# Four layers on a graph: some tiles fetched row by row by SyncE and ScalarE

## The chip, the cores and the metric

One Trainium2 chip, one core. The metric is the device time of one execution in microseconds, the median of several runs. Everything is float32 but for a few helper tables in bfloat16.

## What is computed

Features `x` of 6250 nodes x 256 and 106250 edges, sorted by their destination, go through four layers. Each adds its result to `x` and normalizes: `x = layernorm(x + layer(x))`. Cut to what matters:

```python
# layer 1: attention, 4 heads of 64
alpha = leaky_relu(a_src[src] + a_dst[dst])
ex = exp(alpha - segment_max(alpha, dst)[dst])
out = segment_sum(x_lin[src] * (ex / segment_sum(ex, dst)[dst]), dst)
# layer 2: plain sum, then a perceptron of two matrices
z = (1 + eps) * h + segment_sum(h[src], dst)
# layer 3: two attention layers like the first, one after the other
# layer 4: 16 relations
transformed = einsum('ni,rio->rno', h, weight)
out = segment_sum(transformed[rel_type, src] * norm, dst)
```

In each of the five sums over edges the row of an edge's source has to be fetched from memory, and the sum goes to its destination.

## The kernel before

The edges are cut into 831 tiles of 128 (`TILES`), the nodes into 49 blocks of 128 (`BLOCKS`). A tile whose edges end in two blocks is summed once for each, which makes 879 steps, taken in 59 batches of 15 (`K`, `BATCHES`). A step multiplies the tile's 128 fetched rows on PE with a 128 x 128 matrix of zeros and ones (`onehot`, made by DVE, one column per node of the block), and DVE adds the product from PSUM to the block's sums in SBUF.

Rows are fetched by POOL with one indirect DMA per tile or step: the 128 row numbers stand in a column of an SBUF table, and row i lands in partition i. The program runs stage after stage, with a barrier of all engines between them. Five stages gather:

- `aggregate_attention` (names `a0`, `a2`, `a3`): 879 gathers of rows of 268 values, one per step, into `G` (`sb_a_rows`) of three slots of one batch each. POOL (line 810) may start a batch when the batch three before has been summed up (`summed`). For batch n + 1, DVE and PE work out the maxima and weights while they sum up batch n: DVE needs PE's node scores (line 969) and then all rows of the batch (`rows_in`, before line 974); ScalarE weighs the rows (line 911). SyncE, in a loop of three batches, loads two helper tables for each batch, at lines 828 (`turned01`) and 832 (`marks`). `a0` also writes the first of them.
- `aggregate` (names `a1`, `a4`), the plain passes: 831 gathers of rows of 256 values into a ring of `HOLD` = 57 tiles, in units of three tiles (`TB`), at line 1166. POOL waits before a unit until the sums have freed its places and until the unit four before has arrived. ScalarE only waits for each unit's gathers and then adds 3 to `arrived` (line 1182), for which PE waits. SyncE has nothing to do but two loads at the beginning of `a1`. The table is `node_rows` in `a1` and `relation_rows` in `a4`.

## Time and profile before

| what | us |
|---|---|
| median of three runs | 6835.06 (6828.57 to 6843.2) |
| the profiled execution | 6830.49 |
| its span | 6828.7 |
| first plain pass, POOL's gathers | 1412 to 2458 |
| second attention pass, POOL's gathers | 2676 to 3781 |
| third attention pass, POOL's gathers | 3892 to 4997 |
| last plain pass, POOL's gathers | 5741 to 6782 |

### The profile page before, as it was taken

How to read it: one execution, taken by the hardware profiler on the slowest of the kernel's cores; microseconds unless marked ns; L12 is line 12 of the kernel's file. 1: busy time of each engine (PE TensorE's matmuls, PEld its weight loads, DVE VectorE, ACT ScalarE, POOL GpSimd, SP SyncE). 2: the span in 40 equal slices, each digit the busy share in tenths (PEclk: the TensorE clock that was granted, in tenths of full speed). 3: DMA queues.
4: the chain of work that ended last, by engine and by line, in shares of the span. 5: the costliest groups of instructions: out<-in, count | busy, mean ns of one | idle time of the engine just before them, and what ended most of it. 6: DMA issues, size and time to landing. Idle time of an engine off the chain costs nothing. (4 is left out here: it accounts for less than half of the span.)

```text
span 6828.7 us, 96771 instructions
## 1 busy us (share of the span) xinstructions
PE 4711.4 (69%) x16981; PEld 3317.1 (49%) x16981; DVE 4344.3 (64%) x15040; ACT 3146.0 (46%) x12064; POOL 4138.1 (61%) x4338
## 2 busy tenths in 40 slices
PE   5777777555555555777777677777779997555554
PEld 4444444444333344454444444544468886333342
DVE  4888888755555556777778777777761101555555
ACT  3777777500000015888888577777743332000001
POOL 2777777357777732777777277777720002777775
PEclk8777777777888887777777777777789999878877
DMA  5555555333333312444444444444444444333333
GB/s 163 162 162 162 163 162 161 108 95 105 105 106 105 106 55 78 138 138 139 138 139 139 131 138 137 139 136 137 138 145 159 160 153 131 105 105 105 105 105 115
DMA packets 431718, 883.01 MB, mean 129 GB/s; under 512 B 81617, under 2 KB 262813, under 8 KB 431293
## 3 DMA queue, kind: packets, MB, share of 16 engines
q0 software_dynamic: 207024, 581.79, 30.4%
q1 hardware_dynamic: 217361, 289.49, 12.8%
q10 hardware_dynamic: 6924, 6.92, 0.3%
q8 instruction: 177, 2.90, 0.2%
q14 instruction: 232, 1.90, 0.1%
HBM read 710.63 MB, written 168.96 MB: 129 GB/s over the span
## 5 line engine op out<-in xcount | busy, mean ns | idle before, releaser
L810 POOL DMA_INDIRECT sb_a_rows<-gat_rows,sb_src_rows x2637 | 2518.8, 955 | 1216.4 <-issue 1210.0
L911 ACT ACTIVATE sb_a_rows<-sb_a_rows,sb_a_ex 128x65 f32<-128x65 f32 x10548 | 2546.8, 335 | 5.7
L881 PE MATMUL ps_a_psum<-sb_a_rows,sb_a_onehot 128*128 128x268 f32 x5274 | 2031.2, 534 | 381.9 <-DVE sb_a_onehot L923 210.1
L1197 PE MATMUL ps_a_psum<-sb_a_rows,sb_a_onehot 128*128 x3516 | 1174.6, 489 | 932.9 <-ACTq L1182 610.5
L881 PEld LDWEIGHTS ps_a_psum<-sb_a_rows,sb_a_onehot 128*128 128x128 f32 x5274 | 1246.5, 258 | 920.1 <-DVE sb_a_onehot L923 634.1
L1197 PEld LDWEIGHTS ps_a_psum<-sb_a_rows,sb_a_onehot 128*128 128x128 f32 x3516 | 799.7, 241 | 1307.7 <-issue 1181.3
L1166 POOL DMA_INDIRECT sb_a_rows<-relation_rows,sb_tile_rows x831 | 787.3, 947 | 997.4 <-SPq L1151 744.6
L942 DVE TENSOR_TENSOR sb_sums<-sb_sums,ps_a_psum 128x268 f32 x2460 | 1053.1, 428 | 36.9 <-PE ps_a_psum L881 22.6
L1166 POOL DMA_INDIRECT sb_a_rows<-node_rows,sb_tile_rows x831 | 792.6, 954 | 315.3 <-issue 230.3
L923 DVE TENSOR_SCALAR sb_a_onehot<-sb_iota_f,sb_place 128x128 f32<-128x128 f32 x2637 | 802.1, 305 | 37.4 <-issue 36.0
L1555 PE MATMUL ps_rel_py<-sb_rel_w,sb_rel_xt 128*128 128x256 f32 x3136 | 686.9, 380 | 2.2 <-ACT sb_rel_out L1570 2.2
L854 PE MATMUL ps_a_pnode<-sb_scores,sb_a_turned 128*128 x2655 | 351.6, 192 | 432.3 <-issue 374.2
L1555 PEld LDWEIGHTS ps_rel_py<-sb_rel_w,sb_rel_xt 128*128 128x128 f32 x3136 | 593.4, 190 | 81.5 <-ACT sb_rel_out L1570 2.6
L1211 DVE TENSOR_SCALAR sb_a_onehot<-sb_iota_f,sb_place,sb_edge_w 128x128 f32<-128x128 f32 x879 | 326.4, 372 | 375.8 <-POOLq L1156 198.9
L1225 DVE TENSOR_TENSOR sb_sums<-sb_sums,ps_a_psum 128x256 f32 x879 | 370.5, 422 | 299.5 <-PE ps_a_psum L1197 288.7
L854 PEld LDWEIGHTS ps_a_pnode<-sb_scores,sb_a_turned 128*128 128x128 bf16 x2655 | 265.4, 101 | 593.3 <-issue 525.2
L1225 DVE TENSOR_TENSOR sb_x<-sb_x,ps_a_psum 128x256 f32 x879 | 370.5, 422 | 277.3 <-PE ps_a_psum L1197 273.7
L1730 ACT ACTIVATE sb_mlp_ht<-ps_mlp_pt 128x256 f32<-128x256 f32 x49 | 18.2, 385 | 1083.3 <-PE ps_mlp_pt L1693 1082.2
L556 ACT ACTIVATE sb_end_std<-sb_end_std 128x7 f32<-128x7 f32 x7 | 1.4, 197 | 1061.2 <-DVE sb_end_std L551 1061.2
L1570 ACT ACTIVATE sb_rel_out<-ps_rel_py 128x512 f32<-128x512 f32 x392 | 233.8, 597 | 434.6 <-PE ps_rel_py L1555 434.6
L906 ACT ACTIVATE sb_a_ex<-sb_a_alpha 128x124 f32<-128x124 f32 x177 | 54.3, 307 | 794.5 <-DVE sb_a_alpha L1052 794.5
L1207 DVE TENSOR_SCALAR sb_a_onehot<-sb_iota_f,sb_place 128x128 f32<-128x128 f32 x879 | 265.2, 302 | 182.1 <-issue 116.6
(206 smaller groups left out, 3422.7 us busy)
## 6 DMA issues: line engine op xcount, KB each, us to landing
relation_rows<-sb_rel_out SPq DMA_DIRECT2D x98, 1024.0 KB, 4.4
sb_a_turned<-edge_to_node SPq DMA_DIRECT2D x118, 480.0 KB
sb_a_rows<-gat_rows,sb_src_rows POOLq DMA_INDIRECT x2637
sb_a_places<-places_in_block SPq DMA_DIRECT2D x59, 480.0 KB
edge_to_node<-sb_a_turned SPq DMA_DIRECT2D x59, 480.0 KB
gat_rows<-sb_p_rows SPq DMA_DIRECT2D x21, 938.0 KB, 4.3
sb_f_own_rows<-gat_rows SPq DMA_DIRECT2D x20, 938.0 KB
sb_a_rows<-node_rows,sb_tile_rows POOLq DMA_INDIRECT x831
```

Source lines behind the costliest of these rows:

```text
L810: pool.indirect_dma_start(out=G[:, q % SLOTS, k, :], out_offset=None, in_=g.table, in_offset=bass.IndirectOffsetOnAxis(ap=g.rows[:, q * K ...
L854: last = nc.tensor.matmul(p_node[:, k * 6 * HEADS:(k + 1) * 6 * HEADS], turned01[:, k * P:(k + 1) * P], g.scores[:, bass.ds(blk[k], 1), :, ...
L881: nc.tensor.matmul(p_sum[:, k % OHS, 0:ROW], onehot[:, k % OHS, :], G[:, b, k, :], start=True, stop=True).then_inc(summed, 1)
L911: last = act.activation(part, part, ACT.Copy, scale=ex[:, b, k * HEADS + h:k * HEADS + h + 1])
L923: dve.tensor_scalar(onehot[:, k % OHS, :], g.iota_f[:, :], g.place[:, bass.ds(s, 1)], None, ALU.is_equal)\
L942: dve.tensor_tensor(acc, acc, p_sum[:, k % OHS, 0:ROW], ALU.add)\
L1166: pool.indirect_dma_start(out=G[:, t % HOLD, :], out_offset=None, in_=table, in_offset=bass.IndirectOffsetOnAxis(ap=rows[:, t:t + 1], axis ...
L1197: nc.tensor.matmul(p_sum[:, k % OHS, 0:DIM], onehot[:, k % OHS, :], flat(G[:, bass.ds(slot[k], 1), :]), start=True, stop=True).then_inc(su ...
L1207: dve.tensor_scalar(onehot[:, k % OHS, :], g.iota_f[:, :], g.place[:, bass.ds(s, 1)], None, ALU.is_equal)\
L1211: dve.tensor_scalar(onehot[:, k % OHS, :], g.iota_f[:, :], g.place[:, bass.ds(s, 1)], weights[:, bass.ds(s, 1)], ALU.is_equal, ALU.mult).t ...
L1225: dve.tensor_tensor(acc, acc, p_sum[:, k % OHS, 0:DIM], ALU.add)\
L1555: last = self.nc.tensor.matmul(self.p_y[:, n % self.BANKS, r * DIM:(r + 1) * DIM], self.xT[:, j % 2, f * P:(f + 1) * P], self.w3[:, f, n * ...
```

## The change

A new class `RowFetch` fetches a tile without an indirect DMA. Its engine copies the tile's 128 row numbers into one partition (`indices`), loads them into registers, eight or fewer at a time (`STEP`), issues one DMA of a single row for each into a buffer `held` (`bring`), and when all have landed copies the 128 rows from there to the tile's place in `G` (`put`).

In both plain passes SyncE fetches the 13 tiles 62, 125, ..., 818 with one buffer, each tile in one go once the tile before has arrived. ScalarE fetches the 8 tiles 103, 205, ..., 817, four rows in each unit over 32 units, between its waits for arrivals. POOL leaves these tiles out. The ring has 54 tiles for 57. In the last two attention passes (not in the first) SyncE fetches the last tile of batches 8, 16, ..., 56 with two buffers, 16 rows in each batch, after the load of the marks. SyncE's loop over batches is written out in all three attention passes.

```diff
-HOLD, TB = 57, 3
+TAKEN = range(8, BATCHES - 1, 8)
+BY_SP = range(62, TILES - 12, 63)
+BY_ACT = range(103, TILES - 12, 102)
+HOLD, TB = 54, 3
...
+class RowFetch:
+    STEP = 8
...
+    def indices(self, eng, i, column):
+        eng.dma_start(self.idx[0:1, i % self.bufs, :], self.rows[:, column:column + 1])\
+            .then_inc(self.idx_in[i % self.bufs], 16)
+
+    def bring(self, eng, i, a, z):
+        if a == 0:
+            eng.wait_ge(self.idx_in[i % self.bufs], 16 * (i // self.bufs + 1))
+        for p in range(a, z, self.STEP):
+            n = min(self.STEP, z - p)
+            _, vals = self.nc.values_load_multi_w_load_instructions(
+                self.idx[0:1, i % self.bufs, p:p + n], engines=[self.engine], min_val=0,
+                max_val=self.table.shape[0] - 1, skip_runtime_bounds_check_because=ROWSKIP)
+            for k in range(n):
+                eng.dma_start(self.held[p + k:p + k + 1, i % self.bufs, :],
+                              self.table[bass.ds(vals[k], 1), :])\
+                    .then_inc(self.held_in[i % self.bufs], 16)
+
+    def put(self, eng, i, to):
+        eng.wait_ge(self.held_in[i % self.bufs], 16 * P * (i // self.bufs + 1))
+        eng.dma_start(to, self.held[:, i % self.bufs, :]).then_inc(self.put_in, 16)
+
+    def wait_put(self, eng, i):
+        eng.wait_ge(self.put_in, 16 * (i + 1))
...
@@ attention: POOL
                     for k in range(filled(q)):
+                        if q in taken and k == K - 1:
+                            continue
@@ attention: SyncE
+                def fetch(i, share):
+                    if share == 0:
+                        if i >= 2:
+                            by_sp.wait_put(sp, i - 2)
+                        by_sp.indices(sp, i, TAKEN[i] * K + K - 1)
+                    by_sp.bring(sp, i, share * SHARE, (share + 1) * SHARE)
...
+                    if q in taken:
+                        sp.wait_ge(summed, q * K + K)
+                        by_sp.put(sp, TAKEN.index(q), G[:, q % SLOTS, K - 1, :])
...
-                all_batches(sp, load)
+                    n, share = divmod(q, TAKEN.step)
+                    if n < len(taken):
+                        fetch(n, share)
+
+                for q in range(BATCHES):
+                    load(q, q // SLOTS, q % SLOTS)
@@ attention: DVE
-                        dve.wait_ge(rows_in[m], j * (16 * K) + 16 * filled(n))
+                        dve.wait_ge(rows_in[m], 16 * by_pool(n))
+                        if n in taken:
+                            by_sp.wait_put(dve, TAKEN.index(n))
@@ plain: POOL
                     for t in range(u * TB, (u + 1) * TB):
+                        if t in BY_SP or t in BY_ACT:
+                            continue
@@ plain: SyncE
+                for i, t in enumerate(BY_SP):
+                    by_sp.indices(sp, i, t)
+                    if i:
+                        sp.wait_ge(arrived, BY_SP[i - 1] // TB * TB + TB)
+                    by_sp.bring(sp, i, 0, P)
+                    u = t // TB
+                    room(sp, u)
+                    by_sp.put(sp, i, G[:, t % HOLD, :])
@@ plain: ScalarE
+                SHARE = 4
+                LEAD = P // SHARE + 1
+                i = 0
                 for u in range(TILES // TB):
-                    act.wait_ge(rows_in[u % 4], 16 * TB * (u // 4 + 1))
+                    if i < len(BY_ACT):
+                        first = BY_ACT[i] // TB - LEAD
+                        if u == first:
+                            by_act.indices(act, i, BY_ACT[i])
+                        if first <= u < first + P // SHARE:
+                            by_act.bring(act, i, (u - first) * SHARE, (u - first + 1) * SHARE)
+                        if u == first + P // SHARE:
+                            room(act, u + 1)
+                            by_act.put(act, i, G[:, BY_ACT[i] % HOLD, :])
+                            i += 1
+                    act.wait_ge(rows_in[u % 4], 16 * by_pool(u))
+                    for t in range(u * TB, (u + 1) * TB):
+                        if t in BY_SP:
+                            by_sp.wait_put(act, BY_SP.index(t))
+                        if t in BY_ACT:
+                            by_act.wait_put(act, BY_ACT.index(t))
                     act.sem_inc(arrived, TB)
```

`room` holds the two waits that POOL has before a unit; `by_pool` counts the gathers that POOL still issues.

How POOL's list changes, from its first gather of the program to its last. Before:

```order
38 L810 DMA sb_a_rows<-gat_rows,sb_src_rows 128x268 x879
...
46 L1166 DMA sb_a_rows<-node_rows,sb_tile_rows 128x256 x831
...
50 L810 DMA sb_a_rows<-gat_rows,sb_src_rows 128x268 x879
...
54 L810 DMA sb_a_rows<-gat_rows,sb_src_rows 128x268 x879
...
58 L1166 DMA sb_a_rows<-relation_rows,sb_tile_rows 128x256 x831
```

Of the changed kernel:

```order
38 L867 DMA sb_a_rows<-gat_rows,sb_src_rows 128x268 x879
...
46 L1253 DMA sb_a_rows<-node_rows,sb_tile_rows 128x256 x810
...
50 L867 DMA sb_a_rows<-gat_rows,sb_src_rows 128x268 x872
...
54 L867 DMA sb_a_rows<-gat_rows,sb_src_rows 128x268 x872
...
58 L1253 DMA sb_a_rows<-relation_rows,sb_tile_rows 128x256 x810
```

The plain passes have 21 gathers less, the last two attention passes 7.

SyncE's list in the first plain pass. Before, two small loads (`sb_a_bias`, `sb_a_eps`) are all of it:

```order
70 L1174 DMA sb_a_bias<-L_gnn_b 128x256
71 L1175 DMA sb_a_eps<-L_gnn_eps 128x1
72 L1151 UNCONDITIONAL_BRANCH
73 L1676 UNCONDITIONAL_BRANCH [waits barrier_Pool_Activation_PE_DVE_SP_release]
```

Of the changed kernel, where one tile ends and the next begins (`held` is the buffer, `idx` the row numbers; ISA is the address arithmetic):

```order
489 L738 ISA
490 L738 DMA sb_a_sp_held<-node_rows 1x256
491 L745 DMA sb_a_rows<-sb_a_sp_held 128x256 [waits w_tabbed,p0_copied,p0_put1]
492 L725 DMA sb_a_sp_idx<-sb_tile_rows 1x128x1
493 L734 TENSOR_LOAD sb_a_sp_idx [waits w_first_in,p0_copied]
494 L738 ISA
495 L738 DMA sb_a_sp_held<-node_rows 1x256
496 L738 ISA
497 L738 DMA sb_a_sp_held<-node_rows 1x256
```

The names of the semaphores behind "waits" are those of their first use in the program; the waits are that for the rows' landing, the two of `room`, and after the new row numbers that for the last tile's arrival.

## Rows read from the trace of the kernel before

**Rows 1.** The page, busy us, share of the span and instructions of each engine.

```profile
PE 4711.4 (69%) x16981; PEld 3317.1 (49%) x16981; DVE 4344.3 (64%) x15040; ACT 3146.0 (46%) x12064; POOL 4138.1 (61%) x4338
```

**Rows 2.** Stretches: us, busy of PE, PEld, DVE, ACT, POOL, PEclk, DMA share, GB/s.

```profile
1412.00:2458.00 1046.00, 580.37 (x1750) 398.45 (x1751) 569.83 (x1757) 0.00 (x0) 792.56 (x831) 0.81 0.36 105
...
2676.00:3781.00 1105.00, 810.07 (x2812) 531.65 (x2812) 870.99 (x3391) 869.14 (x3506) 836.47 (x879) 0.74 0.49 138
...
5741.00:6782.00 1041.00, 589.05 (x1751) 398.56 (x1752) 588.92 (x1751) 0.00 (x0) 787.33 (x831) 0.80 0.36 105
```

**Rows 3.** Waits of POOL, whole span: who for whom, us, times, longest us.

```profile
POOL sb_a_rows L1166 <- PE ps_a_psum L1197: 42.3, 139, 0.3
...
POOL sb_a_rows L810 <- PE ps_a_psum L881: 6.4, 21, 0.3
```

**Rows 4.** Timeline of POOL: start, duration, idle before; a pass's first and last gather.

```profile
1412.09 0.98 POOL L1166 DMA_INDIRECT sb_a_rows<-node_rows,sb_tile_rows  x1 [62.48 <-SPq L1151]
...
2456.52 0.95 POOL L1166 DMA_INDIRECT sb_a_rows<-node_rows,sb_tile_rows  x1 [0.31 <-issue]
...
2676.25 0.94 POOL L810 DMA_INDIRECT sb_a_rows<-gat_rows,sb_src_rows  x1 [218.79 <-issue]
...
3779.17 1.02 POOL L810 DMA_INDIRECT sb_a_rows<-gat_rows,sb_src_rows  x1 [0.30 <-issue]
```

**Rows 5.** Waits of DVE for rows, second and third attention pass.

```profile
DVE sb_a_sm L974 <- DMA sb_a_rows<-gat_rows,sb_src_rows: 61.0, 28, 6.8
...
DVE sb_a_sm L974 <- DMA sb_a_rows<-gat_rows,sb_src_rows: 62.8, 32, 6.8
```

**Rows 6.** Waits of SyncE: whole span (first row), second attention pass (second row).

```profile
SPq L1151 <- PEq L1151: 2102.6, 2, 1053.6
...
SPq L828 <- PE ps_a_pnode L854: 788.8, 58, 15.0
```

**Rows 7.** Timeline of SyncE, first and last of six small copies.

```profile
18.78 0.24 SPq L261 DMA_DIRECT2D edge_table<-sb_w_fill_i  x1
...
20.20 0.24 SPq L270 DMA_DIRECT2D weight_table<-sb_w_fill_f  x1
```

**Rows 8.** Lines 832 (60 partitions) and 828 (128): ns min/median/max, first and last start.

```profile
L832 SPq DMA_DIRECT2D sb_a_marks<-segment_marks x177: 344/350/375, 128.0 to 4990.2; - x177
L832 SPq FUSED_REGOPS  x171: 42/46/46, 127.9 to 4952.2; - x171
L832 SPq MOVE sb_a_marks<-segment_marks x171: 29/29/29, 128.0 to 4952.3; - x171
...
L828 SPq DMA_DIRECT2D sb_a_turned<-edge_to_node x118: 328/333/361, 2675.6 to 4986.4; - x118
```

**Rows 9.** Loads on DVE: one value (1075), 15 values (1146, batches 1, 2; 4).

```profile
L1075 DVEq TENSOR_LOAD <-sb_block_of x2637: 296/303/1300, 157.1 to 5024.3; - x189
...
L1146 DVEq TENSOR_LOAD <-sb_block_of x2: 3397/3398/3399, 1441.2 to 1459.7; - x2
...
L1146 DVEq TENSOR_LOAD <-sb_block_of x1: 1553/1553/1553, 1493.6 to 1493.6; - x1
```

**Rows 10.** Timeline: first batch's last gather (POOL), and DVE's first use.

```profile
2693.76 0.94 POOL L810 DMA_INDIRECT sb_a_rows<-gat_rows,sb_src_rows  x1 [0.30 <-issue]
...
2696.61 0.26 DVE L974 TENSOR_TENSOR sb_a_sm<-sb_a_rows,sb_a_node_scores 128x60 f32<-128x60 f32 x1 [6.79 <-DMA sb_a_rows<-gat_rows,sb_src_rows]
```

**Rows 11.** Timeline of DVE in a backlog, additions two steps apart.

```profile
2442.20 0.42 DVE L1225 TENSOR_TENSOR sb_sums<-sb_sums,ps_a_psum 128x256 f32 x1
...
2443.47 0.42 DVE L1225 TENSOR_TENSOR sb_sums<-sb_sums,ps_a_psum 128x256 f32 x1
```

**Rows 12.** Timeline of ScalarE's own DMAs at the program's start.

```profile
6.24 0.43 ACTq L612 DMA_DIRECT2D sb_p_w<-L_gnn_W  x1
...
7.35 0.71 ACTq L615 DMA_DIRECT2D sb_p_att<-L_gnn_att_dst  x1
```

**Rows 13.** The page, DMA queue: packets, MB, share of 16 engines.

```profile
q0 software_dynamic: 207024, 581.79, 30.4%
```

More of the change, by code:

```diff
@@ L56 @@
 SLOPE = 0.2
+ROWSKIP = "row numbers are sources, 0..6249, plus a relation's first row where the table has 16 parts"
 SKIP = "block numbers are counts of 48 comparisons, so 0..48"
@@ L702, in split, with __init__ @@
             w.step(dve, dve.tensor_copy(sc[:, a:z, 2, :], rest))
+class RowFetch:
+    STEP = 8
+    def __init__(self, nc, sem, sb, tag, engine, rows, table, width, bufs):
+        self.bufs = bufs
+        self.nc, self.engine, self.rows, self.table = nc, engine, rows, table
+        self.idx = sb.sb(f"{tag}_idx", [1, bufs, P], U32)
+        self.held = sb.sb(f"{tag}_held", [P, bufs, width], FP32)
+        self.idx_in = [sem(f"{tag}_idx_in{i}") for i in range(bufs)]
+        self.put_in = sem(f"{tag}_put_in")
+        self.held_in = [sem(f"{tag}_held_in{i}") for i in range(bufs)]
+    def indices(self, eng, i, column):
[18 more added lines that the diff above has]
+        eng.wait_ge(self.put_in, 16 * (i + 1))
 def aggregate_attention(nc, sem, g, tag, first=False):
@@ L758, in aggregate_attention @@
         FREE = SLOTS * K
+        taken = () if first else TAKEN
+        if not first:
+            by_sp = RowFetch(nc, sem, sb, f"{tag}_sp", ENG.SP, g.rows, g.table, ROW, 2)
         NCH, PRE = 22, 25
@@ L784, in blocks_of, with by_pool @@
             return vals
+        def by_pool(q):
+            return sum(filled(v) - (v in taken) for v in range(q % SLOTS, q + 1, SLOTS))
         def slot(b):
@@ L817, in _ @@
             def _(sp):
+                SHARE = P // TAKEN.step
+                def fetch(i, share):
[4 more added lines that the diff above has]
+                    by_sp.bring(sp, i, share * SHARE, (share + 1) * SHARE)
                 def load(q, i, b):
@@ L1138, in aggregate @@
         added = sem(f"{tag}_added")
+        by_sp = RowFetch(nc, sem, sb, f"{tag}_sp", ENG.SP, rows, table, DIM, 1)
+        by_act = RowFetch(nc, sem, sb, f"{tag}_act", ENG.Activation, rows, table, DIM, 1)
         AHEAD = OHS - 1
@@ L1149, in loads, with by_pool, room @@
             return vals
+        def by_pool(u):
+            return sum(t not in BY_SP and t not in BY_ACT
+                       for v in range(u % 4, u + 1, 4) for t in range(v * TB, (v + 1) * TB))
+        def room(eng, u):
+            old = (u + 1) * TB - 1 - HOLD
+            if old >= 0:
+                eng.wait_ge(summed, FREE + old + BLOCKS)
+            if u >= 4:
+                eng.wait_ge(arrived, (u - 3) * TB)
         with nc.Block() as block:
@@ L1158, in _ @@
                 for u in range(TILES // TB):
-                    old = (u + 1) * TB - 1 - HOLD
-                    if old >= 0:
-                        pool.wait_ge(summed, FREE + old + BLOCKS)
-                    if u >= 4:
-                        pool.wait_ge(arrived, (u - 3) * TB)
+                    room(pool, u)
                     for t in range(u * TB, (u + 1) * TB):
+                        if t in BY_SP or t in BY_ACT:
+                            continue
                         pool.indirect_dma_start(
```

## The prediction

> **What bounds the kernel now.** Start with the page [rows 1]: no engine is busy more than 69% of the span, so the mean says nothing and each stage has to be read by itself. The table by stretches [rows 2] does that for the two plain passes (first and last row) and for one of the two attention passes that the change touches (between them). Read there what POOL has to do: 831 or 879 row gathers, 757 busy us in a thousand, while DVE has 545 and 566 in the plain passes and 788 in attention. Then look at what POOL waits for [rows 3]: where it waits for PE at all, the longest wait is 0.3 us. That 0.3 is its plain step from one gather to the next, so POOL runs back to back: 0.95 us busy, 0.30 between [rows 4]. From the first to the last gather the period is (2456.52 - 1412.09)/830 = 1.258 us in the first plain pass and (3779.17 - 2676.25)/878 = 1.256 in attention; the last plain pass has 1041/831 = 1.253 [rows 2]. In a plain pass nothing else is near that pace, so each gather taken from POOL is worth its full period.
>
> In attention DVE is fuller, so the question is whether it still waits for rows. It does: 61.0 us and 62.8 us in the two passes ahead of line 974 [rows 5], 1.05 us for each of the 59 batches of 15 x 1.256 = 18.8 us. One gather less in every eighth batch asks for 1.26/8 = 0.16 us a batch, a seventh of that slack.
>
> **What is removed.** Each plain pass loses 21 gathers (13 tiles go to SyncE, 8 to ScalarE), each of the last two attention passes 7:
> 21 x 1.258 + 21 x 1.253 = 52.7 us, and 14 x 1.256 = 17.6 us. Sum 70.3 us, if those who now fetch are never late. The profiled execution took 6830.5 us (span 6828.7) and would come to 6760.2; the median of the runs is 6835.1, 4.6 us above it, a shift that I carry along: 6835.1 - 70.3 = 6764.8.
>
> **What is added on SyncE in a plain pass** is the term that decides. SyncE does nothing there now; it waits 2102.6 us for the ends of the two passes [rows 6]. For one tile it will do 16 loads of 8 indices and 128 copies of one row, each with its address arithmetic.
>
> A copy of one row: near the start of the program six copies of one small row each stand back to back on this engine, 0.24 us long and (20.20 - 18.78)/5 = 0.284 apart [rows 7]. The new ones take their address from a register; a copy that does so today is preceded by a FUSED_REGOPS of 46 ns and a MOVE of 29 ns [rows 8], each with the 0.04 us step behind it: 0.284 + 0.086 + 0.069 = 0.44 us, 56.3 us for 128. The bound above is a copy as long as that of 60 partitions, 0.350 in the same group: 0.107 more, 70.0 us for 128; the bound below has no MOVE, 47.5 us. I take 0.44, since it is not the register that makes a copy long: the one of 128 partitions with a register takes 0.333, no more than that of 60.
>
> A load of 8 indices isn't in the trace. Of one value a load takes 303 ns on DVE; of 15 values it takes 1553 in one batch and 3397 and 3399 in two others [rows 9]. In a straight line that is 0.92 us or 1.85 us for eight. Which of the two? The loads of 15 start at multiples of 60 bytes, and batch 4 (byte 240, a multiple of 16) is the short one, batches 1 and 2 (60 and 120) the long ones. The new loads start every 32 bytes, so I take the short form: 16 x (0.92 + 0.04) = 15.4 us; the long form would make 30.2.
>
> So the fetching takes 71.7 us of SyncE's time per tile. Behind it come the landing of the last row (a gather lands 2696.61 - 2694.70 = 1.9 us after its instruction [rows 10]), the copy into the tile's slot, 0.35 us to issue and 1.9 to land, and some 0.2 us for semaphores. That makes C = 76.1 us from one arrival to the next, since with one buffer SyncE starts a tile only when the tile before has arrived. POOL's time between two of SyncE's tiles is that of 736 gathers over 12 intervals, 61.3 each: 77.1 and 76.8 us. SyncE fits, by one microsecond.
>
> What it costs if that cover is gone: with C above 77, each of twelve intervals is late by the difference. Some is free at the end, since twelve tiles follow the last fetched one and DVE does a backlog at 0.635 us a step [rows 11] plus a fifteenth of its load of 3.39, so 0.86 instead of 1.25 each: 4.6 us. The loss per pass is 12 x (C - 77) - 4.6, and of the 26.3 us nothing is left at C = 79.6.
>
> **What is added on ScalarE in a plain pass.** Today it only passes on arrivals. In 256 of the 277 units of three tiles (3 x 1.255 = 3.77 us) it gets one load of 4 values, 0.57 us by the line of the short form, and 4 copies. Its own copies took 0.43 to 0.71 us at the program's start, for far larger tiles [rows 12]. At 0.43 a unit is 0.6 + 4 x (0.47 + 0.155) = 3.1 us, hidden; at 0.71 it is 4.2. I take the former as the ceiling, because the rows are the small ones. Behind these copies stands the word "arrived", for which PE waits at once and POOL four units later.
>
> **What is added in attention.** SyncE gets 2 loads and 16 copies a batch, 2 x 0.96 + 16 x 0.44 = 9.0 us. They stand behind the load of the marks and ahead of the next batch's line 828, before which SyncE waits 788.8/58 = 13.6 us today [rows 6]; loads of the long form (10.8 us) fit too. DVE gets one more wait in 7 batches, for a copy issued a batch before. I price all this at nothing. So too the shorter ring of 54 tiles for 57, since POOL never waits for sums [rows 3], and the loops of SyncE written out.
>
> **Where the Trainium skill speaks against the change.** In a plain pass the DMA engines are busy 36%, in attention 49% [rows 2], and POOL never pauses: the issue is short, not the transport. The Trainium skill (DMA: Bandwidth & Descriptors, "Issuing engines are not separate DMA queues") says that all issuers share the same 16 engines and that issuing from several saves only the sequencer's issue time, "usually small relative to the DMA itself". By that rule the time would stay at 6835 (rival 3); here the issue is the whole period. The same page ("Why a DMA increments its semaphore by 16 and not by 1") lets a copy of one partition run on a single DMA engine. No row tells the engines apart, but a packet takes 0.160 us in the mean (30.4% of 16 engines' span over 207024 packets, [rows 13]), so that 128 rows are 20 us on one engine in every 77, beside gathers at 36%: it would not fill.
>
> **Rivals.**
> 1. SyncE is much too slow, and the kernel slower than before. Loads of the long form make C = 76.1 + 14.8 = 90.9: 12 x 13.9 - 4.6 = 162 us late, 136 lost per pass, 6835 + 272 - 18 = 7089 us. Copies of 0.350 do nearly the same, C = 89.8 and 7063. It decides from C = 79.6 on. For it: no copy of one row with a register is in the trace. Against it: rows 7 and 9. Chance 0.14.
> 2. SyncE is a little late, C from 77.4 to 79.4. At 78.5 it is 13.4 us per pass, 6792 us. For it: one microsecond of margin, which a slower landing or fetching of instructions eats. 0.15.
> 3. The transport is the bound, or the new rows slow the gathers by what they save: 6835. Against it: 36% busy. 0.05.
> 4. ScalarE needs 4.2 us a unit: 256 x 0.43 = 110 us late, 6835 + 2 x 84 - 18 = 6985. 0.04.
> 5. Attention gives nothing, because DVE's own chain takes over what POOL frees: 6835 - 53 = 6782. Against it: the 61 us. 0.07.
> The change does what it says: POOL's list has 810 gathers for 831 and 872 for 879.
>
> **How the numbers follow.** The forecast, all of it hidden, has 0.55: 6765 us, by itself 6757 to 6775. Rivals 2, 5 and 3 reach up to 6838; with them 0.82 is held, and rivals 1 and 4 (0.18) stay outside. A measurement of this kernel can tell about 0.2% (14 us) from no change. Faster: 0.55 + 0.07 + 0.14 = 0.76; same: rival 3 and the edge of rival 2, 0.06; slower: 0.18.
>
> **What the profile after would show.** POOL's period still at 1.25 us, 810 gathers in about 1015 us per plain pass and 872 in 1095. On SyncE copies 0.44 apart and loads near 0.9 us. If the loads show 1.8, or the copies 0.35, rival 1 holds, and PE waits for the word of arrival in lumps, once in 63 tiles. In attention DVE's wait for rows falls by about 8.8 us a pass; if it doesn't, rival 5. If POOL waits longer than 0.3 us for anyone, that one has become the bound.

## The result: 1.1% less time, 73 us

The changed kernel takes 6758.21 us (median of 4 runs, 6756.45 to 6761.73) beside 6831.82 for the kernel before (4 runs). The ratio is 0.989, with a 95% interval of 0.9873 to 0.9907. The profiled executions took 6830.49 and 6757.26 us, 73.2 less.

The page after, in the order of [rows 1], and the DMA queue of [rows 13]:

```profile
PE 4672.7 (69%) x16981; PEld 3303.3 (49%) x16981; DVE 4344.5 (64%) x15040; ACT 3145.7 (47%) x12064; POOL 4081.2 (60%) x4282
...
q0 software_dynamic: 204336, 574.37, 30.7%
```

DVE, ScalarE and PE have the same number of instructions as before and nearly the same busy time. POOL has 56 instructions fewer. 56 x 0.95 = 53 us of its 57 us less are the gathers themselves.

POOL's stretches of gathers after, with the columns of [rows 2]: first plain pass, second attention pass, last plain pass.

```profile
1413.00:2434.00 1021.00, 584.61 (x1747) 402.77 (x1748) 569.59 (x1754) 0.00 (x0) 772.78 (x810) 0.80 0.39 110
...
2650.00:3745.00 1095.00, 804.12 (x2812) 524.75 (x2812) 869.35 (x3388) 868.33 (x3503) 828.75 (x872) 0.75 0.50 140
...
5695.00:6711.00 1016.00, 580.72 (x1748) 402.63 (x1749) 589.75 (x1749) 0.00 (x0) 767.42 (x810) 0.80 0.39 111
```

The same sums are done in stretches 25, 10 and 25 us shorter, at the same granted clock to within 0.01 (0.80, 0.75 and 0.80 where it was 0.81, 0.74 and 0.80). The share of the DMA engines rises by 0.03 in the plain passes, where the rows come one by one, and by 0.01 in attention. To the hundredth of a microsecond the stretches are read from POOL's timeline, as in [rows 4]; first and last gather of the first plain, the second attention and the last plain pass:

```profile
1413.25 0.98 POOL L1253 DMA_INDIRECT sb_a_rows<-node_rows,sb_tile_rows  x1 [61.47 <-issue]
...
2432.61 0.94 POOL L1253 DMA_INDIRECT sb_a_rows<-node_rows,sb_tile_rows  x1 [0.30 <-issue]
...
2649.96 0.94 POOL L867 DMA_INDIRECT sb_a_rows<-gat_rows,sb_src_rows  x1 [216.41 <-issue]
...
3743.20 0.95 POOL L867 DMA_INDIRECT sb_a_rows<-gat_rows,sb_src_rows  x1 [0.30 <-issue]
...
5695.32 0.97 POOL L1253 DMA_INDIRECT sb_a_rows<-relation_rows,sb_tile_rows  x1 [744.01 <-POOLq L2050]
...
6708.92 0.94 POOL L1253 DMA_INDIRECT sb_a_rows<-relation_rows,sb_tile_rows  x1 [0.30 <-issue]
```

| pass | before, us (gathers) | after, us (gathers) | less | period before, after |
|---|---|---|---|---|
| first plain | 1044.43 (831) | 1019.36 (810) | 25.07 | 1.258, 1.260 |
| second attention | 1102.92 (879) | 1093.24 (872) | 9.68 | 1.256, 1.255 |
| third attention | 1103.63 (879) | 1093.98 (872) | 9.65 | 1.257, 1.256 |
| last plain | 1039.22 (831) | 1013.60 (810) | 25.62 | 1.252, 1.253 |

That is 70.0 us. Another 3.8 come behind the last gather of the plain passes, where POOL drains its queue before the barrier. POOL's drain there, before (line 1151) and after (line 1241), in ns with the start of the first and the last:

```profile
L1151 POOLq DRAIN  x2: 19642/19649/19656, 2445.7 to 6769.4; - x2
```

```profile
L1241 POOLq DRAIN  x2: 17377/17400/17424, 2422.2 to 6698.5; - x2
```

It ended at 2445.7 + 19.65 = 2465.4, 8.85 us after the start of the last gather, and ends now at 2439.6, 7.0 us after it. DVE waits for the barrier that comes of it. DVE's first instruction behind the last plain pass, before and after:

```profile
6789.84 2.38 DVE L546 BATCH_NORM_STATS2 sb_end_stats<-sb_x 128x6 f32<-128x256 f32 x7 [3.42 <-PEq L1938]
```

```profile
6716.67 2.39 DVE L550 BATCH_NORM_STATS2 sb_end_stats<-sb_x 128x6 f32<-128x256 f32 x7 [1.11 <-PEq L2050]
```

Before, DVE had been idle for 3.42 us when it could start, after the change for 1.11. The drain still ends behind DVE's last addition, so its earlier end is gained in full.

Now SyncE and ScalarE. By line, in the form of [rows 8]: the loads of numbers (734), the address arithmetic and the one-row copies (738, those of the first plain pass), and the copy into the tile's place (745).

```profile
L734 SPq TENSOR_LOAD <-sb_a_sp_idx x640: 685/782/1172, 1415.4 to 6683.4; - x160
L734 ACTq TENSOR_LOAD <-sb_a_act_idx x512: 477/483/721, 1422.5 to 6688.1; - x171
...
L738 SPq FUSED_REGOPS  x5120: 37/37/51, 1416.2 to 6687.1; - x197
L738 SPq DMA_DIRECT2D sb_a_sp_held<-node_rows x1664: 224/225/368, 1416.4 to 2411.5; - x185
L738 ACTq DMA_DIRECT2D sb_a_act_held<-node_rows x1024: 222/223/557, 1423.2 to 2413.7; - x171
...
L745 SPq DMA_DIRECT2D sb_a_rows<-sb_a_sp_held x40: 493/505/1508, 1490.2 to 6689.3; - x40
```

A row takes SyncE 0.42 us with its steps, a load of eight numbers 0.78, a tile 66.6 to 67.6 us. What SyncE waits for in the first plain pass shows that this fits (who for whom, us, times, longest us):

```profile
SPq L734 <- ACTq L1294: 59.1, 12, 5.8
...
SPq L744 <- DMA sb_a_sp_held<-node_rows: 17.1, 12, 1.9
```

Twelve times SyncE stands ahead of the loads until the word of its last tile's arrival, 4.9 us in the mean (59.1/12). This holds the tile's landing as well as the spare time of the interval; the spare time alone is measured further down, with a tile every 50. And POOL, over the whole span (compare [rows 3]):

```profile
POOL sb_a_rows L1253 <- PE ps_a_psum L1309: 51.7, 165, 1.1
```

POOL still never stands still for long, but the longest wait has grown from 0.3 to 1.1 us. The run with the structure alone (below), in which nobody fetches and the ring has 54 tiles, has it too, with 1.2 us in the first plain pass. It comes with the ring, not with the fetching.

### The profile page after: what moved, and what is told of

Its sections match the earlier page's. It is cut to its first block and busy times, and to the rows that moved or that the text cites. A ratio compares the mean times of both kernels' runs of the same rounds, so it can differ in the third digit from the quotient of the medians.

```text
span 6755.3 us, 118462 instructions
## 1 busy us (share of the span) xinstructions
PE 4672.7 (69%) x16981; PEld 3303.3 (49%) x16981; DVE 4344.5 (64%) x15040; ACT 3145.7 (47%) x12064; POOL 4081.2 (60%) x4282
## 5 line engine op out<-in xcount | busy, mean ns | idle before, releaser
L954 PE MATMUL ps_a_psum<-sb_a_rows,sb_a_onehot 128*128 128x268 f32 x5274 | 2001.1, 526 | 402.6 <-DVE sb_a_onehot L996 230.2
L1253 POOL DMA_INDIRECT sb_a_rows<-relation_rows,sb_tile_rows x810 | 767.4, 947 | 991.1 <-POOLq L2050 744.0
L1015 DVE TENSOR_TENSOR sb_sums<-sb_sums,ps_a_psum 128x268 f32 x2460 | 1052.7, 428 | 35.7 <-PE ps_a_psum L954 20.6
L1253 POOL DMA_INDIRECT sb_a_rows<-node_rows,sb_tile_rows x810 | 772.8, 954 | 309.0 <-issue 280.7
```

The lines of the kernel that those rows point to most:

```text
L954: nc.tensor.matmul(p_sum[:, k % OHS, 0:ROW], onehot[:, k % OHS, :], G[:, b, k, :], start=True, stop=True).then_inc(summed, 1)
L1015: dve.tensor_tensor(acc, acc, p_sum[:, k % OHS, 0:ROW], ALU.add)\
L1253: pool.indirect_dma_start(out=G[:, t % HOLD, :], out_offset=None, in_=table, in_offset=bass.IndirectOffsetOnAxis(ap=rows[:, t:t + 1], axis ...
```

## The experiments

Twelve kernels were run in three groups. Each ratio is to the kernel before in runs on the same chip; the median of before was 6833.59, 6839.87 and 6830.74 us in the three groups. The edits are shown against the changed kernel.

### The parts, one at a time

**The structure alone**: nobody fetches, the ring has 54 tiles and SyncE's loop is written out.

```diff
-TAKEN = range(8, BATCHES - 1, 8)
-BY_SP = range(62, TILES - 12, 63)
-BY_ACT = range(103, TILES - 12, 102)
+TAKEN = range(8, 8, 8)
+BY_SP = range(0)
+BY_ACT = range(0)
```

> Nothing is taken from POOL (831 and 879 gathers in every pass); what stays of the change is the ring of 54 tiles, SyncE's loop over batches written out, and the constants in DVE's wait. Theory (the gain is the number of gathers times POOL's period): no change, 6832 us within 8, POOL's period 1.25 to 1.26 us. Rival (a part of the 73 us comes from the rest of the edit): 3 us or more below 6832. It also shows how long after its last gather POOL's DRAIN ends in a plain pass: 8.9 us in the kernel before and 7.0 in the changed one. If the ring or the wait lists do that, 7.0 here; if the number of gathers does, 8.9.

**Attention alone**:

```diff
-BY_SP = range(62, TILES - 12, 63)
-BY_ACT = range(103, TILES - 12, 102)
+BY_SP = range(0)
+BY_ACT = range(0)
```

> Only the attention part: 7 gathers fewer in each of the last two attention passes, the plain passes with 831. Theory: 14 x 1.256 = 17.6 us less than before, 6814 us, and POOL's stretch from first to last gather 9 us shorter in both passes. Rival (DVE's own chain takes over what POOL frees): 6832, DVE's wait for rows goes down by 9 us a pass but other waits grow by as much.

**SyncE in the plain passes alone**:

```diff
-TAKEN = range(8, BATCHES - 1, 8)
+TAKEN = range(8, 8, 8)
...
-BY_ACT = range(103, TILES - 12, 102)
+BY_ACT = range(0)
```

> Only SyncE's 13 tiles in each plain pass, nothing by ScalarE, nothing in attention. Theory: 2 x 13 x 1.255 = 32.6 us less, 6799 us. POOL does a whole 62 gathers between two tiles of SyncE, 77.8 us, so SyncE has still more time. Rival (SyncE holds up the arrivals): less gain than 25 us, and PE waits in lumps every 63 tiles.

**ScalarE in the plain passes alone**:

```diff
-TAKEN = range(8, BATCHES - 1, 8)
-BY_SP = range(62, TILES - 12, 63)
+TAKEN = range(8, 8, 8)
+BY_SP = range(0)
```

> Only ScalarE's 8 tiles in each plain pass. Theory: 2 x 8 x 1.255 = 20.1 us less, 6812 us; a unit's load and four copies take 2.4 us of the 3.77 between two arrivals. Rival (the copies delay the word of arrival and PE pays for it): less than 12 us gained.

| run | us | ratio, 95% interval | against the structure alone | predicted for the part |
|---|---|---|---|---|
| structure | 6837.52 | 1.0009 (1.0000 to 1.0019) | | 0 |
| attention | 6820.33 | 0.9982 (0.9972 to 0.9992) | -17.2 | -17.6 |
| SyncE | 6803.57 | 0.996 (0.9946 to 0.9974) | -34.0 | 26 x 1.256 = -32.6 |
| ScalarE | 6821.07 | 0.9983 (0.9973 to 0.9992) | -16.5 | 16 x 1.256 = -20.1 |

The three parts add up to 67.7 us, and each is worth its gathers within 4 us. Against the times expected above (6814, 6799 and 6812 us) they came out 6, 5 and 9 us too slow; some 4 of that is what the structure alone loses here, and 2 that the kernel before is at 6833.59 in this group. Against that kernel ScalarE's part gained 12.5 us, just over the 12 below which its rival would have held; its stretches (1036.32 and 1030.34 us for 1045.93 and 1039.30) show 9.6 and 9.0 of the 10.0 expected in each pass. Attention's 17 us end rival 5 (attention gives nothing). The structure is no gain and at most a loss of 0.19%. Its profile shows the first stage, whose gathers nobody changed, at 1290.6 us for 1283.9, from its first gather to the first of the plain pass. Among the kernel before, the changed one and these four it took 1284 to 1291 us; why is open.

This also shows how far the sum of parts can be trusted. By the ratios (1.0009 and 0.989) the changed kernel lies 81 us below the structure alone, 13 more than the three parts, and the interval of the changed kernel's ratio is 12 us to either side. The spans of the profiled executions are 6836.4 us for the structure alone and 6755.3 for the changed kernel, 81.1 apart, and can be split by stage, each counted from its first gather to the first of the next stage that gathers (the last one to the end). Of the 81.1 us 5.1 come before the first plain pass, where nothing was changed. Attention gives 20.6, and 19.0 in the run of its own. The two plain stages give 27.7 and 27.8, together 55.5; SyncE's part alone gives 16.3 and 17.4, ScalarE's 9.6 and 9.2, together 52.5.

The 3 us between these two have two sources. The stretches of gathers are shorter by 52.3 us in the changed kernel and by 49.8 in the two runs together; in each of these two POOL stood still once in the first plain pass for 1.8 or 1.9 us, where the structure alone and the changed kernel have 1.2 and 1.1. Another 0.9 us comes from the end of the pass, and half a microsecond is lost again outside the passes. POOL's drain in these two runs (SyncE alone, then ScalarE alone), read as above:

```profile
L1241 POOLq DRAIN  x2: 18146/18174/18202, 2438.1 to 6743.2; - x2
```

```profile
L1241 POOLq DRAIN  x2: 19469/19506/19544, 2442.5 to 6755.0; - x2
```

The drain ends 7.5 us after the last gather's start in the first (818 gathers) and 8.8 in the second (823). In the structure alone it is 8.85 (831), in the changed kernel 7.0 (810). So SyncE's part brings 1.4 us a pass here, ScalarE's next to nothing, and both together 1.9. The expectation of the first run had asked whether the ring or the number of gathers does this. It is the number: the ring of 54 with 831 gathers keeps 8.85.

### What is added, what is removed

**Only removed**: POOL leaves the 56 gathers out and nobody fetches them.

```diff
-                    if q in taken:
-                        sp.wait_ge(summed, q * K + K)
-                        by_sp.put(sp, TAKEN.index(q), G[:, q % SLOTS, K - 1, :])
...
-                    if n < len(taken):
-                        fetch(n, share)
...
-                        if n in taken:
-                            by_sp.wait_put(dve, TAKEN.index(n))
...
-                    for t in range(u * TB, (u + 1) * TB):
-                        if t in BY_SP:
-                            by_sp.wait_put(act, BY_SP.index(t))
-                        if t in BY_ACT:
-                            by_act.wait_put(act, BY_ACT.index(t))
```

The plain passes' fetching on SyncE and ScalarE is taken out in the same way.

> Everything that the change removes and nothing that it adds: POOL leaves out the same 56 gathers and nobody fetches those rows, so the sums take what an earlier tile left in the slot. Theory: as the changed kernel, 6758 us within 5, since nobody waits for SyncE or ScalarE. Rival (the fetching costs something): 6 us or more below 6758.

6770.1 us, ratio 0.9898 (0.9881 to 0.9914). The changed kernel has 0.989. The expected 6758 us was missed by 12 in the median; the kernel before took 6839.87 us in this group, 8 more than beside the changed kernel, so the ratios are what can be compared. They differ by 5 us (0.0008), within their intervals. In the profiled execution (6758.44 us, the fastest of the four) POOL's plain stretches are 1019.46 and 1014.35 us, against 1019.36 and 1013.60 with the fetching, and the attention stretches 1093.7 and 1093.1 against 1093.2 and 1094.0. All the fetching of SyncE and ScalarE is thus hidden to within 1 us a pass. Rivals 2 to 4 (SyncE or ScalarE late, transport the bound) have nothing left to explain. The drain ends 7.0 us after the last gather here too, so its earlier end also belongs to the gathers left out and not to the fetching.

**Only added**: everything is fetched, but put into a tile of its own, and POOL gathers all 831 and 879 rows too. The tile did not fit beside a ring of 54, so the ring has 52.

```diff
-HOLD, TB = 54, 3
+HOLD, TB = 52, 3
...
-        eng.dma_start(to, self.held[:, i % self.bufs, :]).then_inc(self.put_in, 16)
+        eng.dma_start(self.aside[:, :], self.held[:, i % self.bufs, :]).then_inc(self.put_in, 16)
...
-                        if t in BY_SP or t in BY_ACT:
-                            continue
```

> Everything that the change adds and nothing that it removes: SyncE and ScalarE fetch the same rows, but put them into a tile of their own that nobody reads, while POOL makes all 831 and 879 gathers. (The ring has 52 tiles, to make room.) Theory (the fetching is hidden in SyncE's and ScalarE's idle time): 6832 us, POOL's period unchanged at 1.25 to 1.26. Rival 3 of the prediction (the new rows slow the gathers in the shared DMA engines): POOL's period up by 0.5% or more, 6850 us or more.

6862.65 us, ratio 1.0033 (1.002 to 1.0046), so 23 us slower than before, where no change was expected, and past the 6850 us that the expectation named for rival 3. POOL's waits in the first plain pass:

```profile
POOL sb_a_rows L1250 <- PE ps_a_psum L1306: 35.6, 87, 4.3
```

The longest is 4.3 us, and the period between gathers is 1.274 and 1.267 us for 1.258 and 1.252: 830 x 0.016 + 830 x 0.015 = 26 us. It could be the added rows, or the ring. A single gather takes 949 ns for 946, which makes 5 us of the 26; this is dealt with below. The others are standstills, and they lie in the first 150 us of the pass only, while rows are added all through it. The longest of them, and SyncE's first copy of a whole tile in this pass:

```profile
1487.36 0.95 POOL L1250 DMA_INDIRECT sb_a_rows<-node_rows,sb_tile_rows  x1 [4.33 <-PE ps_a_psum L1306]
```

```profile
1498.63 0.54 SPq L746 DMA_DIRECT2D sb_a_sp_aside<-sb_a_sp_held  x1
```

The standstill is over 11 us before that copy is issued, so the last copies can't be its cause. That speaks for the ring, but doesn't show it. So the run was repeated **with the ring of 54**, leaving out only the last copy into the tile's place (a semaphore is raised instead):

```diff
-        eng.dma_start(to, self.held[:, i % self.bufs, :]).then_inc(self.put_in, 16)
+        eng.sem_inc(self.put_in, 16)
...
-                        if t in BY_SP or t in BY_ACT:
-                            continue
```

> The fetching alone again, now with the ring of 54 tiles and without the last copy: SyncE and ScalarE fetch all rows into their buffers and drop them, POOL makes all 831 and 879 gathers. In e5_added_only, with a ring of 52, POOL stood still for 3 to 5 us a few times in the first 150 us of each plain pass and lost 13 us there, while its single gathers were no longer. Theory (that was the shorter ring, not the transport): here the time is that of e1_structure, 6836 us within 5, and POOL's period in the last plain pass 1.252. Rival (the rows compete with the gathers): the standstills or a longer period stay, 6850 us or more.

6835.78 us, ratio 1.0006 (0.9997 to 1.0016), the same as the structure alone (1.0009). POOL's waits in the first plain pass:

```profile
POOL sb_a_rows L1249 <- PE ps_a_psum L1305: 26.5, 84, 1.1
```

The expectation also named a period of 1.252 us in the last plain pass. In the profiled execution it is 1.2575, and this execution is the slowest of the ten (6843.65 us). The added rows aren't the reason, since the same is seen where none are added. POOL's gathers in the first attention pass, which the change leaves alone, in ns (min/median/max), in the kernel before and here:

```profile
L810 POOL DMA_INDIRECT sb_a_rows<-gat_rows,sb_src_rows x878: 942/946/1368, 129.4 to 1239.9; - x176
```

```profile
L865 POOL DMA_INDIRECT sb_a_rows<-gat_rows,sb_src_rows x877: 942/949/1358, 129.9 to 1239.7; - x176
```

In four of the profiled executions (the two runs with added rows, and those with a tile every 50 and every fourth batch) a gather takes 949 ns and its steady step is 1.254 us in all five passes. In the others it is 946 or 947 and 1.251. Over 4299 gathers 3 ns are 13 us. Taking them off leaves 1043.8 - 830 x 0.003 = 1041.3 us for the last plain stretch, and one wait of 1.9 us makes most of the rest of the distance to the 1039.3 of the structure alone.

So the 7168 one-row copies beside full gathers cost nothing that can be measured. Between the two runs lie 22.8 - 5.0 = 18 us (each against its own before). In the profiled executions, both with gathers of 949 ns, the plain stretches are 9.4 and 7.6 us longer with the ring of 52, and the standstills account for all of it. The two tiles of the ring are the cause as far as the place of the standstills shows it; strictly the runs also differ in the 56 last copies. The prediction's sentence on the DMA engines, that at 36% busy they have room, is borne out. The Trainium skill (DMA: Bandwidth & Descriptors, "Issuing engines are not separate DMA queues") holds that issuing from several engines saves only the sequencer's time. That is what these runs show, with the difference that here this time was the whole period of the loop: 56 x 1.256 = 70 us. The prediction's estimate of 20 us on one DMA engine for a tile's 128 rows was too high. SyncE's queue (q1 on the page) has 12.8% of 16 engines' span in the structure alone and 13.1% here, some 340 us for 40 tiles, or roughly 8 us a tile with its row numbers.

### The alignment of the loads

The prediction chose the short form of the load because it starts at a multiple of 16 bytes. Here the numbers lie **4 bytes on**, and nothing else is different:

```diff
-        self.idx = sb.sb(f"{tag}_idx", [1, bufs, P], U32)
+        self.idx = sb.sb(f"{tag}_idx", [1, bufs, P + 4], U32)
...
-        eng.dma_start(self.idx[0:1, i % self.bufs, :], self.rows[:, column:column + 1])\
+        eng.dma_start(self.idx[0:1, i % self.bufs, 1:P + 1], self.rows[:, column:column + 1])\
...
-                self.idx[0:1, i % self.bufs, p:p + n], engines=[self.engine], min_val=0,
+                self.idx[0:1, i % self.bufs, p + 1:p + 1 + n], engines=[self.engine], min_val=0,
```

> The changed kernel with the row numbers one place further on, so that SyncE's loads of 8 and ScalarE's of 4 start 4 bytes behind a multiple of 16. Theory (a load that does not start on 16 bytes has the long form): loads of 8 near 1.75 us instead of 0.78, SyncE's time per tile 66.7 + 16 x 0.97 = 82 us, C = 86, each interval 9.5 us over POOL's 76.9: 12 x 9.5 - 4.6 = 109 us late per pass, 6758 + 218 = 6976 us or so. Rival (the length of a load has another cause, such as the batch): loads stay at 0.78 and the time at 6758.

7063.39 us, ratio 1.0328 (1.031 to 1.0345). The loads by line, and who waits for the word of arrival in the first plain pass:

```profile
L734 SPq TENSOR_LOAD <-sb_a_sp_idx x640: 1828/1928/2127, 1412.8 to 6991.4; - x160
L734 ACTq TENSOR_LOAD <-sb_a_act_idx x512: 1073/1101/1282, 1419.9 to 6969.4; - x171
...
POOL sb_a_rows L1253 <- ACTq L1294: 144.5, 49, 12.9
PE ps_a_psum L1309 <- ACTq L1294: 452.3, 139, 22.0
```

Eight numbers take 1.93 us for 0.78, four take 1.10 for 0.48. SyncE's cycle, from one put to the next, is 88.9 us in the mean, longer than POOL's 77. This is rival 1, its place and its mechanism (it had C = 90.9 and 7089 us), and it makes the kernel 3% slower than before. Where the numbers start decides between gain and loss, and [rows 9] had shown it. The kernel before bears it out in more batches than the rows show: of the first 16 loads of 15 values on DVE in the first plain pass, those of batches 0, 4, 8 and 12 take 1.55 to 1.57 us, the other twelve 3.39 to 3.41.

The expected time was 87 us too low, 8 of which are this group's slower kernel before. Two terms were small: the load at 1.75 us instead of 1.93 (16 x 0.18 = 2.9 us a tile, 12 tiles in each of two passes, 69 us), and the first tile, which is late as well, so that there are 13 intervals and not 12 (2 x (88.9 - 77) = 24 us). Together they are 93 us, 14 more than are missing; what gives these back stays open.

### SyncE's margin

To read SyncE's natural cycle it must be the bound. Here it fetches **every 50th tile**, 16 in a pass:

```diff
-BY_SP = range(62, TILES - 12, 63)
+BY_SP = range(50, TILES - 12, 50)
```

> The changed kernel with SyncE taking every 50th tile of the plain passes (16 tiles in a pass for 13). POOL then has 49 gathers less ScalarE's share between two of them, 60.9 us, and SyncE needs 66.7 us for fetching and some 4.5 around it. Theory (the plain pass goes by the slower of the two, C = 71 us on SyncE): the last tile, 800, arrives at 75 + 15 x 71 = 1140 us after the start of the pass instead of 971, so each pass is some 160 us longer, 7075 us. Rival (SyncE's wait for the arrival of its last tile is not what sets the pace): below 6850.

7055.39 us (one run). SyncE's copies into the tile's place:

```profile
1484.41 0.54 SPq L745 DMA_DIRECT2D sb_a_rows<-sb_a_sp_held  x1
...
1556.34 0.51 SPq L745 DMA_DIRECT2D sb_a_rows<-sb_a_sp_held  x1
...
1626.74 0.49 SPq L745 DMA_DIRECT2D sb_a_rows<-sb_a_sp_held  x1
```

The distances here are 71.9 and 70.4 us, and in the rest of the pass 70.3 to 71.4, 70.7 in the mean of all fifteen. C is therefore 71 us, where the prediction said 76.1, and the margin to POOL's 77 is 6 us, where it said one. Rival 2 was further away than its 0.15 told. The run came out 20 us under the expected 7075. The expectation left out the time that is won back behind the last fetched tile, which the prediction had at 4.6 us for 12 tiles. At the same rate the 30 tiles behind tile 800 give 12 us a pass, which would cover the 20; it was not measured.

### More of it

If POOL's gathers are all that counts, taking more of them off should give more. **In attention, every fourth batch** for every eighth (14 a pass for 7):

```diff
-TAKEN = range(8, BATCHES - 1, 8)
+TAKEN = range(4, BATCHES - 1, 4)
```

> The changed kernel with SyncE fetching the last tile of every fourth batch in the last two attention passes (14 in a pass for 7), 32 rows in each batch. By the changed kernel's trace 32 rows are 16.7 us of SyncE in a batch of 18.7. Theory (DVE still has slack, SyncE just fits): 14 gathers fewer, 17.6 us less than 6760, 6742 us. Rival (SyncE's loads of the helper tables come late, or DVE is the bound by now): less than 9 us gained, PE waits for edge_to_node.

6774.94 us, ratio 0.9915 (0.9899 to 0.9932): not 17.6 us faster than the changed kernel but some 17 slower, by the ratios. A batch now asks SyncE for 4 loads and 32 copies. The waits of its second attention pass, with SyncE's own last:

```profile
PE ps_a_pnode L927 <- DMA sb_a_turned<-edge_to_node: 68.3, 17, 9.3
POOL sb_a_rows L867 <- PE ps_a_psum L954: 16.9, 23, 1.9
DVE sb_a_sm L1049 <- DMA sb_a_rows<-gat_rows,sb_src_rows: 28.4, 20, 6.9
...
SPq L894 <- PE ps_a_pnode L927: 4.9, 1, 4.9
```

In the changed kernel the first and the last of these read so:

```profile
PE ps_a_pnode L927 <- DMA sb_a_turned<-edge_to_node: 9.3, 1, 9.3
...
SPq L894 <- PE ps_a_pnode L927: 322.2, 57, 14.4
```

SyncE's slack ahead of its table loads is gone: 13.6 us a batch before [rows 6], 5.7 in the changed kernel (322.2/57), 4.9 us in the whole pass here. Now PE waits 17 times for `turned01`, which SyncE brings too late. Four batches take SyncE 76.0 us from one copy into place to the next, and POOL's 59 gathers at the step of this execution, 1.254, take 74.0. The fetching engine has become the bound. The expected 6742 had taken its share as hidden, which held at a half of it.

**On ScalarE, every 72nd tile** for every 102nd (11 a pass for 8), in 22 units with 8 and 4 rows by turns:

```diff
-BY_ACT = range(103, TILES - 12, 102)
+BY_ACT = range(73, TILES - 12, 72)
...
-                SHARE = 4
-                LEAD = P // SHARE + 1
+                UNITS = 22
+                LEAD = UNITS + 1
+                CUT = [min(P, 12 * (v // 2) + 8 * (v % 2)) for v in range(UNITS + 1)]
```

> The changed kernel with ScalarE fetching every 72nd tile of the plain passes for every 102nd (11 tiles for 8), 4 and 8 rows by turns in a unit. A unit with 8 rows is 0.8 + 8 x 0.47 = 4.6 us in 3.77, one with 4 is 2.4, so ScalarE is behind by at most 0.8 and makes it good in the next. POOL then has 736 - 2 gathers or so less between SyncE's tiles: 76.3 us against 71 that SyncE needs. Theory: 6 gathers fewer, 7.5 us less, 6752. Rival (a word of arrival late by 0.8 us costs PE): no gain, 6760 or more.

6754.59 us, ratio 0.9885 (0.9869 to 0.9902). POOL's plain stretches are 1016.22 and 1011.90 us, 3.1 and 1.7 less than in the changed kernel, while three gathers less are worth 3.8 in each. The periods have grown to 1.261 and 1.255 and take the rest. It has the lowest median of all, 3 us over the expected 6752, but by 0.05%, which the intervals do not tell from the changed kernel.

**Both**:

```diff
-TAKEN = range(8, BATCHES - 1, 8)
+TAKEN = range(4, BATCHES - 1, 4)
...
-BY_ACT = range(103, TILES - 12, 102)
+BY_ACT = range(73, TILES - 12, 72)
```

> e10 and e11 together: 20 gathers fewer than the changed kernel. Theory: the gains add, 25 us less than 6760, 6735 us, as the stages are apart. Rival: that of e10 or e11.

6771.65 us, ratio 0.9915 (0.9898 to 0.9931), where 6735 was expected. It carries the loss of the denser attention; ScalarE's few us can't be told apart in it.

## Where the prediction was off, and where it was right

The mechanism was right: POOL's period times the gathers removed, everything added hidden. The step that failed is the last of its sum, the 4.6 us from the profiled execution to the median, "a shift that I carry along". In the changed kernel it measured 0.95 us. Beside it the sum had no term for the end of the plain passes, where POOL's drain ends 1.9 us earlier a pass, 3.8 in all. Both made the forecast too high, and nothing in its range was meant for that side.

**The bound.** "In a plain pass nothing else is near that pace, so each gather taken from POOL is worth its full period." The run with the gathers only removed shows it, and so do the three parts. The mean period of 1.258 in the first plain pass is a little more than a gather is worth: it holds seven gathers of 1.7 to 2.6 us at the start of the pass, seen before and after, and the steady step is 1.251.

**The removed gathers, 70.3 us.** The stretches gave 70.0, but not in the predicted shares. The plain passes gave 50.7 for 52.7, the attention passes 19.3 for 17.6, so that a part of the agreement in the sum is luck. What the plain passes lack is mostly the ring: "So too the shorter ring of 54 tiles for 57, since POOL never waits for sums" was priced at nothing, and POOL's longest wait went to 1.1 us, its period from 1.258 to 1.260. With the structure alone the two stretches were 1045.93 and 1039.30 us, 1.5 and 0.1 longer than before. [rows 3] told only that 57 was enough, not by how much; with two tiles less than 54, at 52, it cost another 18 us. Why attention gave 1 us a pass more stays open.

**The forecast's value, 6765, was 6.8 us too high.** Three terms make this:
- 2.9 us are the sum's own: 6760.2 for the profiled execution, 6757.26 measured. The term missing is the end of the plain passes. The prediction counted from first to last gather, while the stage ends with POOL's drain, and this ends 1.9 us a pass earlier in relation to the last gather. From the first gather of a stage to the first of the next that gathers (the last to the end of the program), the four changed by -27.45, -9.25, -10.15 and -27.69 us, what lies before them took 1.15 us more, and that makes the 73.4 by which the span fell.
- 3.6 us are the shift of 4.6 "that I carry along" from the profiled execution to the median. In the changed kernel it was 0.95. It belonged to three runs, not to the kernel: the median of before over four runs lies 3.2 us lower, at 6831.82. This is the largest term.
- 0.2 us are rounding.

The forecast's lower bound, 6757, had 8 us of room and all of it was needed. 0.989 x 6831.82 is 6756.7, just beneath it; the median of the runs is 1.2 above it. Both ends of the range had been filled with ways to lose, and the way to gain (a later end than the last gather, a base that is lower) had no term.

**SyncE's cycle, C = 76.1 us.** Too large by 5. A row takes 0.42 us for 0.44, since the copy is 225 ns long, not 243, and the address arithmetic 37 and not 46: 128 x 0.02 = 2.6 us. A load takes 0.78 us for 0.92: 2.2 us. The straight line from 303 ns to 1553, taken from DVE, gave too much at eight (worked out again it is 0.93, not 0.92); whether the line or the engine makes the difference was not told apart. The wait for the rows' landing measured 1.4 us in the mean and 1.9 at most, for 1.9, and the copy into place 0.505 + 2.0 for 0.35 + 1.9. The choice of the short form of the load, on which 1.1% faster or 3% slower hung, was right, and right for the reason given.

**ScalarE's unit, at most 3.1 us.** One load of 0.48 (0.57 predicted) and four copies at 0.22 in the median, 0.28 in the mean, make some 2.4 of 3.77 us. The ceiling of 0.43 was far off, but on the safe side. The row nearest in kind was the one-row copy on the neighbouring engine.

**Attention priced at nothing.** Right at 7 tiles a pass: the run of attention alone gave 17.2 of 17.6 us. At 14 it costs more than it saves, because SyncE's 5.7 us of slack in a batch are used up.

**What the profile after would show.** The period stayed, and the gathers took 1019, 1014 and 1093 us. DVE's wait for rows was to fall by 8.8 us a pass. In the second attention pass it reads

```profile
DVE sb_a_sm L1049 <- DMA sb_a_rows<-gat_rows,sb_src_rows: 55.1, 36, 6.8
```

and in the third 59.6, so it fell by 6 and 3 from [rows 5], while the pass got shorter by 9.7. With attention alone it reads 62.5 in the second pass, for 62.0 with the structure alone, and that stage got shorter by 9.7 too. By the prediction's test ("if it doesn't, rival 5") one would have doubted a gain that was there. The sum of one wait is no ledger of a stage: which wait ends last changes from batch to batch. The stage's length is the test. And "if POOL waits longer than 0.3 us for anyone, that one has become the bound" was too strict: it waits 1.1 us in single places, and the period is up by 0.1 to 0.2%.

## What to carry to other kernels

When an engine runs back to back and everything else waits for it, an item taken away is worth its whole period, busy time and gap, as long as the engine that takes it over keeps its own cycle below the interval. Work out that cycle instruction by instruction, and look for its margin ahead of what that engine already had to deliver. Let numbers for registers start at a multiple of 16 bytes: here it was 0.78 us for 1.93 a load. The difference between one profiled execution and the median of a few runs is noise until more runs show it, so compare forecasts with the profiled execution, and leave room on both sides.

## What the runs showed of the hardware that was not expected

- A TENSOR_LOAD of 8 values on SyncE takes 0.78 us from an address that is a multiple of 16 bytes and 1.93 from one 4 bytes on; of 4 values on ScalarE 0.48 and 1.10. The direction was read from [rows 9]; that the factor is as much as 2.5 and 2.3 was not expected.
- The drain behind POOL's gathers in a plain pass ends later when the pass has more of them: 8.85 us after the last gather's start with 831, 8.8 with 823, 7.5 with 818, 7.0 with 810, and 7.0 with 807, whether the other rows are fetched or not. In the attention passes, with 865 to 879 gathers of other rows, it ends after 6.6 to 6.7. Why is open, and it was worth 3.8 us here.
- A gather of 128 rows takes POOL 946 or 947 ns in ten of the fourteen profiled executions and 949 in four, in all five passes of each. Over some 4250 gathers that is up to 13 us, more than most of the effects asked about here. What sets it is open.
- The ring's size has an edge: 57 tiles no wait over 0.3 us, 54 tiles 1.1, 52 tiles 4.3 and a period 0.9% longer in the mean of the first plain pass than with 54 and the same gathers (1.274 for 1.263). The longest waits lie in the first 150 us of the pass, where the ring first comes round.
- A DMA of one row takes the same 0.22 us to issue on SyncE and on ScalarE, a quarter of the gather's 0.95 for 128 rows: row by row costs the issuing engine 54 us a tile for POOL's 1.26, and pays only because those engines stood idle.
